# Two-layer state-space, attention and expert kernel: attention scores issued in single-head units, 71 instead of 72 expert blocks, and edits at the block borders

## The diff under test

Four things change.

1. `BLOCKS0` is 71 instead of 72: 64 full blocks and at most seven more partly filled ones. The loops over blocks get an odd last block.
2. Attention on TensorE: key-major and query-major scores are both cut into single-head units. For each key block there are four slots; a slot waits for one key-major bank, and alternates the matmuls of the key-major unit of head h with those of the query-major unit of head 1 - h. The query-major work runs 10 units ahead instead of 8. ScalarE's wait is for one unit.
3. Attention elsewhere: the copy of the output bank moves from VectorE to ScalarE, the negation and split of the maxima from VectorE to GpSimd, the maxima get two buffers, the stacks of pair p + 3 are loaded once pair p - 1 is done (before: those of p + 4 once p is done).
4. At stage borders: the shared expert's weights are loaded, split and waited for in four column parts; the bias wait in GpSimd's loop comes later; the one-hot products of the second routing move from VectorE to GpSimd and their matmuls are spread otherwise, so that the slot table is finished inside the q and k stage; the stores of q and k change their order; the semaphores between layers are cleared by five engines and not by one.

The core of the diff:

```diff
-BLOCKS0 = 2 * NT + E
+BLOCKS0 = 2 * NT + E - 1
+assert BLOCKS0 % 2 == 1
...
     def __exit__(self, *error):
         if error[0] is None and self.clear:
             with self.nc.Block() as block:
+                sems = self.memory.semaphores
+
                 @block.sync
                 def _(sp):
-                    for s in self.memory.semaphores:
+                    for s in sems[0::5]:
                         sp.sem_clear(s)
+
+                @block.gpsimd
+                def _(pool):
+                    for s in sems[1::5]:
+                        pool.sem_clear(s)
+
+                @block.tensor
+                def _(pe):
+                    for s in sems[2::5]:
+                        pe.sem_clear(s)
+
...
@@ -915,11 +950,15 @@
                     turn_hidden(i - 1, 1 - s, before)
                     up(i, s, turn)
                     down(i - 1, 1 - s, before)
-            turn_hidden(BLOCKS0 - 2, 0, 0)
-            up(BLOCKS0 - 1, 1, 0)
-            down(BLOCKS0 - 2, 0, 0)
-            turn_hidden(BLOCKS0 - 1, 1, 0)
-            down(BLOCKS0 - 1, 1, 0)
+            turn_rows(BLOCKS0 - 1, 0, BLOCKS0 // 2)
+            turn_hidden(BLOCKS0 - 3, 0, 0)
+            up(BLOCKS0 - 2, 1, 0)
+            down(BLOCKS0 - 3, 0, 0)
+            turn_hidden(BLOCKS0 - 2, 1, 0)
+            up(BLOCKS0 - 1, 0, 0)
+            down(BLOCKS0 - 2, 1, 0)
+            turn_hidden(BLOCKS0 - 1, 0, 0)
+            down(BLOCKS0 - 1, 0, 0)
 
         @block.scalar
         def _(act):
...
@@ -975,13 +1017,15 @@
                 for i, s in ((j * 2 + 1, 1), (j * 2 + 2, 0)):
                     turned(i - 1, 1 - s, j)
                     gated(i, s, j)
-            turned(BLOCKS0 - 2, 0, 0)
-            gated(BLOCKS0 - 1, 1, 0)
-            turned(BLOCKS0 - 1, 1, 0)
+            turned(BLOCKS0 - 3, 0, 0)
+            gated(BLOCKS0 - 2, 1, 0)
+            turned(BLOCKS0 - 2, 1, 0)
+            gated(BLOCKS0 - 1, 0, 0)
+            turned(BLOCKS0 - 1, 0, 0)
 
 
...
@@ -1104,6 +1149,12 @@
 
         @block.gpsimd
         def _(pool):
+            for i in range(NC // W):
+                s, cols = i % 2, slice(i * W, (i + 1) * W)
+                pool.wait_ge(blocks_hot, i + 1)
+                nc.gpsimd.tensor_scalar(placed[s][:, :, 0, :], hot_block[s][:], const["part_no"], None, ALU.mult)
+                nc.gpsimd.tensor_tensor(placed[s][:, :, 1, :], hot_block[s][:], spread(const["tile_no1"][:, cols], 2, [P, W, NB]),
+                                        ALU.mult).then_inc(hot_ready, 1)
             pool.wait_ge(token_ready, 1)
             for s in range(XN):
                 pool.wait_ge(xn_stored[s], stored(NT // XN - 1))
...
                     nc.tensor.matmul(ps_total, const["ones"], OHb[:], start=True, stop=True).then_inc(rank_done, 1)
-                if n == PLACE_FROM - 1:
+                if n == PLACE_FROM - 2:
                     pe.wait_ge(totals_read, 1)
                     nc.tensor.matmul(ps_table, const["ones"], zeros[:], start=True, stop=False)
-                if n >= PLACE_FROM and (n - PLACE_FROM) % 2 == 0 and (n - PLACE_FROM) // 2 < NC // W:
-                    place((n - PLACE_FROM) // 2)
-            nc.tensor.matmul(ps_table, const["ones"], zeros[:], start=False, stop=True).then_inc(table_done, 1)
+                if n in PLACES:
+                    place(PLACES.index(n))
+                if n == PLACES[-1]:
+                    nc.tensor.matmul(ps_table, const["ones"], zeros[:], start=False, stop=True).then_inc(table_done, 1)
 
         @block.scalar
         def _(act):
...
@@ -1349,7 +1398,7 @@
 TG = NT // G1
 
 
-LEAD = 8
+LEAD = 10
 SCORE_BANKS = (4, 5, 7)
 EXP_BASE = 4
 STACK_LOADS = 16 * 13
...
@@ -1497,15 +1547,15 @@
 
             for s in range(2):
                 sp.sem_inc(o_stored[s], STORES)
-            for p in range(1, RING):
+            for p in range(1, RING - 1):
                 load(p, p)
                 if p == 1:
                     maxima(0, 0)
 
             def body(p, s):
                 maxima(p + 1, (s + 1) % RING)
-                sp.wait_ge(pv_done, p * QT + QT + 2)
-                load(p + RING, s)
+                sp.wait_ge(pv_done, p * QT + 2)
+                load(p + RING - 1, (s + RING - 1) % RING)
                 store(p, s)
 
             def load_rows(b):
...
@@ -1596,6 +1651,15 @@
                     last = nc.gpsimd.tensor_copy(vs[s][:, h, :, 0:HD], v[:, bass.ds((p // (HEADS // 2)) * QT, QT), bass.ds(col, HD)])
                 last.then_inc(v_ready, 1)
 
+            def negate(p):
+                pool.wait_ge(topmost_ready, p + 1)
+                if p > 0:
+                    pool.wait_ge(turned, p)
+                nc.gpsimd.tensor_scalar(negated[:], topmost[:], -1.0, None, ALU.mult)
+                nc.gpsimd.tensor_scalar(neg[:, :, 0, :], topmost[:], -1.0, None, ALU.mult).then_inc(high_ready, 1)
+                pool.wait_ge(high_ready, p + 1)
...
@@ -1616,8 +1680,17 @@
                 if more:
                     pool.wait_ge(pv_done, p * QT + 2)
                     stage(p + 1, (s + 1) % 2)
-
-            over_pairs(pool, body)
+                    negate(p + 1)
+
+            negate(0)
+            for p in range(PAIRS):
+                body(p, p % RING, p // RING, PAIRS - 1 - p)
+
+        def unit_of(u):
+
+            qb, n = u // 2, u % 2
+            kb = (qb - LEAD // 2) % QT
+            return qb, (qb // 4 + kb // 4 + n) % 2
 
         def first_ranges(qb, half):
 
@@ -1627,7 +1700,7 @@
                 out.append((0, lo, min(cut, hi)))
             if max(cut, lo) < hi:
                 out.append((1, max(cut, lo), hi))
-            return out
+            return out[::-1]
 
         def second_ranges(kb, half):
...
-            def first(p, s, u):
-
-                qb, half = u // 2, u % 2
-                pe.wait_ge(s1_read, reusable(p * UNITS + u))
-                for n, (side, a, b) in enumerate(first_ranges(qb, half)):
-                    for h in range(2):
-                        tile = head_rows(h, 0, FIRST_ROWS)
-                        last = T.matmul(ps[:, 2 * half + h, a - half * 512:b - half * 512], qs[s][tile, qb * P:(qb + 1) * P].bitcast(F22),
-                                        ks[s][tile, side, a:b].bitcast(F22), start=n == 0, stop=True, skip_group_check=True)
-                if half == qb // 4:
-                    for part_no in range(2):
-                        for h in range(2):
-                            tile = head_rows(h, 0, ROW_TILE)
-                            after = slice(part_no * ROW_TILE, P)
-                            last = T.matmul(ps[:, 2 * half + h, qb % 4 * P + after.start:qb % 4 * P + P], tri_q[tile, part_no, :],
-                                            tri_k[s][tile, part_no, after], start=False, stop=True, skip_group_check=True)
-                last.then_inc(s1_done, 1)
+            def query_major(p, u, h, step):
+
+                s, (qb, half) = p % RING, unit_of(u)
+                bank = ps[:, 2 * (u % 2) + h, :]
+                ranges, diagonal = first_ranges(qb, half), half == qb // 4
+                if step < len(ranges):
+                    side, a, b = ranges[step]
+                    tile = head_rows(h, 0, FIRST_ROWS)
+                    mm = T.matmul(bank[:, a - half * 512:b - half * 512], qs[s][tile, qb * P:(qb + 1) * P].bitcast(F22),
+                                  ks[s][tile, side, a:b].bitcast(F22), start=step == 0, stop=True, skip_group_check=True)
+                elif diagonal and step >= 2:
+                    tile = head_rows(h, 0, ROW_TILE)
+                    at, after = qb % 4 * P, slice((step - 2) * ROW_TILE, P)
+                    mm = T.matmul(bank[:, at + after.start:at + P], tri_q[tile, step - 2, :], tri_k[s][tile, step - 2, after],
+                                  start=False, stop=True, skip_group_check=True)
+                if h == 0 and step == (3 if diagonal else len(ranges) - 1):
+                    mm.then_inc(s1_done, 1)
 
             def score_free(p, u):
 
                 before = u - 3 if u >= 3 else (-2, -1, -3)[u]
                 return p * SCORES + before + 1 + EXP_BASE
 
-            def second(p, s, kb, half):
-
-                u = (kb * 2 + half) * 2
-                banks = [SCORE_BANKS[(u + h) % 3] for h in range(2)]
-                pe.wait_ge(exp_ready, score_free(p, u + 1))
-                for n, (side, a, b) in enumerate(second_ranges(kb, half)):
-                    for h in range(2):
-                        tile = head_rows(h)
-                        last = T.matmul(ps[:, banks[h], a - half * 512:b - half * 512], ks[s][tile, side, kb * P:(kb + 1) * P].bitcast(F22),
-                                        qs[s][tile, a:b].bitcast(F22), start=n == 0, stop=True, skip_group_check=True)
-                if half == kb // 4:
-                    for part_no in range(2):
-                        for h in range(2):
-                            tile = head_rows(h, 0, ROW_TILE)
```

(180 more changed lines are left out.)

47 lines of the change are left out of this document (21 added, 26 removed).

## The computation

```python
x = L0_attn_x                                   # (4, 1024, 256)
xn = _layernorm(x)
x = x + _L0_attn_ref(xn, ...) + _L0_ffn_ref(xn, ...)
xn = _layernorm(x)
x = x + _L1_attn_ref(xn, ...) + _L1_ffn_ref(xn, ...)

# _L0_ffn_ref
out = shared                                    # one expert for all tokens
for e in range(8):                              # cw: scores of the two chosen experts, else 0
    out = out + cw[..., e:e + 1] * (silu(x @ Wg[e].T) * (x @ Wu[e].T) @ Wd[e].T)

# _L1_attn_ref, n_heads = 16, head_dim = 16
scores = einsum("bqhd,bkhd->bhqk", q, k) / 4 + slopes * -abs(pos_k - pos_q)
out = einsum("bhqk,bkhd->bqhd", softmax(scores), v).reshape(B, L, D) @ Wout + bout
```

## Baseline

| | |
|---|---|
| median of 3 runs | 1832.44 us |
| the profiled execution | 1829.11 us, span 1827.3 us |
| TensorE matmul / weight load busy | 1661.8 us (91%) / 1012.8 us |
| VectorE / ScalarE / GpSimd busy | 1157.3 / 850.8 / 316.1 us |
| mean granted clock | 0.964 |
| DMA | 168.08 MB, 92 GB/s |

### Profiler output for the unedited kernel

One profiled execution on the slowest core, in us unless ns is written; L12 is line 12 of the kernel. 1 busy time (PEld: TensorE's weight loads), 2 busy tenths in 40 slices (PEclk: granted clock), 3 DMA queues, 4 the chain that ended last, 5 costly groups with the idle time before them and its releaser, 6 DMA issues. The chain is left out here.

```text
span 1827.3 us, 35244 instructions
## 1 busy us (share of the span) xinstructions
PE 1661.8 (91%) x11344; PEld 1012.8 (55%) x11345; DVE 1157.3 (63%) x1711; ACT 850.8 (47%) x1613; POOL 316.1 (17%) x512
## 2 busy tenths in 40 slices
PE   5897999999997999697899799999999999998988
PEld 5564666666664789443899444444444444444435
DVE  5762222222222577585656779999999999998963
ACT  3411222222222332342444067777777777776771
POOL 0002222222222343001730101111111111111100
PEclk9998999999998999798899689999999999999999
DMA  5621111111112121366653444444344444445523
GB/s 177 236 75 32 43 46 46 46 46 43 46 43 79 51 60 55 105 244 228 164 169 114 75 76 79 79 78 78 79 78 79 78 78 78 78 89 97 127 82 122
DMA packets 107181, 168.08 MB, mean 92 GB/s; under 512 B 22949, under 2 KB 70309, under 8 KB 106701
## 3 DMA queue, kind: packets, MB, share of 16 engines
q1 hardware_dynamic: 89100, 132.52, 28.2%
q0 software_dynamic: 10560, 28.85, 6.6%
q10 hardware_dynamic: 7424, 5.35, 0.9%
HBM read 119.59 MB, written 46.55 MB: 91 GB/s over the span
## 5 line engine op out<-in xcount | busy, mean ns | idle before, releaser
L1760 ACT ACTIVATE prob<-ps_attn 128x512 f32<-128x512 f32 x1024 | 555.8, 595 | 236.4 <-PE ps_attn L1686 161.5
L1790 DVE TENSOR_REDUCE top<-ps_attn 128x2 f32<-128x1024 f32 x512 | 601.1, 1218 | 67.0 <-PE ps_attn L1662 36.1
L1679 PE MATMUL ps_attn<-q_stack,k_stack 54*128 54x512 f32 (+3 forms) x1408 | 261.3, 412 | 40.9 <-ACT prob L1760 17.7
L1679 PEld LDWEIGHTS ps_attn<-q_stack,k_stack 54*128 54x128 f32 x1408 | 119.2, 186 | 307.9 <-ACT prob L1760 262.5
L1699 PE MATMUL ps_attn<-prob,v_stage 128*32 128x512 f32 x2048 | 276.3, 612 | 2.6 <-DVE o_stage L1840 2.6
L1655 PE MATMUL ps_attn<-k_stack,q_stack 52*128 52x512 f32 (+3 forms) x1408 | 218.1, 387 | 18.8 <-DVE top L1790 6.4
L966 DVE TENSOR_TENSOR hidden<-silu,ps_routed 128x512 f32<-128x512 f32 x72 | 49.5, 687 | 217.0 <-PE ps_routed L894 217.0
L1655 PEld LDWEIGHTS ps_attn<-k_stack,q_stack 52*128 52x128 f32 x1408 | 130.8, 195 | 41.9 <-DVE top L1790 22.9
L894 PE MATMUL ps_routed<-wg,rows_t 128*128 x288 | 137.5, 600 | 0.9 <-ACT rows_t L933 0.5
L903 PE MATMUL ps_routed<-wd,hidden_t 128*128 x576 | 136.2, 379 | 1.0 <-DVE hidden_t L971 1.0
L894 PE MATMUL ps_routed<-wu,rows_t 128*128 x288 | 135.8, 594 | 0.0
(11 more groups left out here) (289 smaller groups left out, 2450.1 us busy)
## 6 DMA issues: line engine op xcount, KB each, us to landing
k_stack<-k_dram SPq DMA_DIRECT2D x192, 128.0 KB
y_rows_dram<-y_rows SPq DMA_DIRECT2D x72, 128.0 KB, 1.7
xn_rows_dram<-xn_stage SPq DMA_DIRECT2D x64, 128.0 KB, 1.7
wi_raw<-in_wi SPq DMA_DIRECT2D x8, 1024.0 KB, 5.3
wo_raw<-in_wo SPq DMA_DIRECT2D x8, 1024.0 KB, 7.8
q_dram<-qk_part SPq DMA_DIRECT2D x16, 512.0 KB, 2.8
k_dram<-qk_part SPq DMA_DIRECT2D x16, 512.0 KB, 3.8
q_stack<-q_dram SPq DMA_DIRECT2D x64, 128.0 KB
```

The lines of the kernel that those rows point to most:

```text
L1679: last = T.matmul(ps[:, banks[h], a - half * 512:b - half * 512], ks[s][tile, side, kb * P:(kb + 1) * P].bitcast(F22), qs[s][tile, a:b].bi ...
L1760: nc.scalar.activation(prob[kb % 2][:, c, :], ps[:, SCORE_BANKS[u % 3], :], ACT.Exp, scale=UNIT[c % 2]).then_inc(exp_ready, 1)
L1790: V.reduce_max(top[:, half, :, qb], ps[:, 2 * half:2 * half + 2, :], AX.X).then_inc(s1_read, 1)
```

## A guess before measuring

Attention was to set most of the gain, with VectorE next and SyncE's loop about as long as the 20.8 us pair; 56 us from attention, 5.7 from the block and 5 from borders gave about 67 us: 1766 us, range 1738 to 1800.

## On the chip

New time over old: 1.0461, so slower.

The changed kernel takes 1917.62 us in the median (1915.67 to 1921.05, 4 runs), the kernel before 1833.2 us: a ratio of 1.0461, 95% interval 1.0441 to 1.0481. It is 84 us slower; forecast were 67 us less.

The account below looks back on a forecast made before the run.

Parts of the forecast that it names:

- this loop: In attention, SyncE issues maxima, then stack loads, then query-major scores need them; about as long as a pair, some 20 to 21 us.
- The prediction's other side: In attention, the strongest case for a slower kernel: a pair could take 23.2 us, the kernel 1840 us; chance of slower 0.03.
- late stacks: In attention, stacks may arrive late since they are prefetched one pair less deep; a pair could then take 23.2 us.
- Its other reason: On TensorE in attention, slots pairing ranges of unequal length may serialize matmuls that ran side by side; 23.2 us a pair.
- 1.8 us off a pair: In attention, a pair falls from 22.6 to 20.8 us; over 31 pairs that is 56 us.
- VectorE next: In attention, VectorE was expected to limit next, with about 19.8 us a pair after copy and negations move away.
- single-head slots would take waits out of TensorE's busy time: In attention, TensorE's busy share holds drains waiting for banks; single-head slots keep both halves of its rows fed across them.
- a period of 20.8 us: In attention, the forecast time of one pair of heads, 1.8 us less than the 22.6 us before.
- 5.7 us for the block: In layer 0, where TensorE is completely full, dropping one block saves 5.7 us, all on the path.
- 5 us for the borders: At stage borders, the edits overlap work with idle stretches; an estimated 5 us together, with the least behind it.

## Review

### Why the prediction was wrong

**The main cause.** The changed kernel is 84 us slower because its stack loads come too late and stand in a loop with the turn of the maxima. With the loads alone put back to where they were before the change it took 1806.6 us instead of 1917.6. With only VectorE's turn moved ahead of the two reductions of its key block it took 1836.0 us, in one run. The late loads alone, in the kernel before, cost 17 us, all of it in the last five pairs. So it takes both: loads that follow the maxima and that the very next pair needs, and a turn that is queued on VectorE behind reductions made from those loads. With a lead of ten these reductions fall into the turn's key block; that is read from the code, and no run changed the lead alone.

**The size of the loop was the step that failed.** The prediction named this loop (SyncE issues the maxima, then the loads of the stacks, then the scores that need them) and put it at 20 to 21 us. It measured 25.2 us in the trace:

| part of the loop | us |
|---|---|
| landing to the end of the turn (1400.5 to 1404.2) | 3.7 |
| eight issues of maxima, to the first load (to 1409.6) | 5.4 |
| issues of the 13 loads, until the last (to 1416.4) | 6.8 |
| last issue to landing | 9.35 |

The prediction gave no terms for its 20 to 21 us. The only landing that it quoted is the 3.71 us of the maxima's transfers of 2 KB each; with it in the last row the table adds up to 19.6 us, so the landing is the likely term that was too small. The stacks come in transfers of 48 to 128 KB, and the last one, of 64 KB, landed after 9.35 us. The kernel before had such a landing in its own chain, once, at the start of attention:

```profile
1047.86 14.10 DMA tri_by_key<-in_tri_by_key
```

A loop of 25.2 us is longer than the pair of 22.6 us from which the forecast started, and so it sets the period: the forecast of a faster kernel does not survive this term.

**The risk had been named, but too small and too unlikely.** The prediction's other side was a pair of 23.2 us and 1840 us, with late stacks as one of its two reasons, and a chance of 0.03. The distances averaged 26.54 us. Its other reason, that matmuls of unequal length on the two halves of the rows run one after the other, did not come about as a net loss: the same slots with the loads in time took 1806.6 us, against 1816.2 us with attention as before.

**Where the 102 us of attention lie.** A steady pair lost 2.3 us against the kernel before (25.2 and 22.86 us) and 3.3 us against what the slots take when nothing is late (21.9 us). The first 26 distances average 25.5 us instead of 23.1, which is 61.5 us; the last five hold the other 40.4 us.

TensorE's clock has a share in the first part. Stretches of the changed kernel (busy time of TensorE, of its weight loads, VectorE, ScalarE, GpSimd; then granted clock, DMA share, GB/s), the wait and what follows it:

```profile
1422.90:1425.70 2.80, 0.00 (x0) 0.00 (x0) 0.46 (x2) 0.00 (x0) 1.31 (x6) 1.00 0.12 45
1425.70:1428.50 2.80, 2.75 (x24) 1.38 (x28) 1.61 (x2) 2.06 (x4) 1.62 (x2) 0.77 0.20 56
```

After 3.23 us without a matmul the granted clock of the next 2.8 us was 0.77, so part of them ran at 1.2 and not at 2.4 GHz. The length of the wait does not order it: the wait of the pair before, 2.01 us, was followed by 1.00, and that of the pair after, only 1.74 us, by 0.54 over 3.4 us. The Trainium skill, page "TensorE: Matmul & The Clock Gate", section "HAM oscillation — how this bites in real kernels", describes how waits for a transfer make the array restart at half rate each time; this trace agrees in direction, with 0.91 to 0.94 over 200 us of attention against 0.98 to 1.00 before, but not for every wait. What it cost was not taken apart by a run, and it is small: most of the loop is issues and transfers. From the landing at 1425.7 us to the next it took 25.1 us, from the one at 1450.8 us, where the low clock fell on the very scores that the turn waits for, 26.1 us.

The larger part of the last five pairs' loss comes from transfers and waits that stand ahead of a pair's stacks. Issues of SyncE in the changed kernel:

```profile
1725.04 5.24 SPq L1537 DMA_DIRECT2D q_stack<-neg_top_t  x8
1730.32 1.29 SPq L1568 DMA_DIRECT2D wi_raw<-r_dram  x2
...
1737.72 0.35 SPq L1440 DMA_DIRECT2D tri_by_key<-in_tri_by_key  x1
1762.13 5.24 SPq L1537 DMA_DIRECT2D q_stack<-neg_top_t  x8
1767.42 1.29 SPq L1568 DMA_DIRECT2D wo_raw<-r_dram  x2
...
1798.72 5.24 SPq L1537 DMA_DIRECT2D q_stack<-neg_top_t  x8
```

These two pairs lasted 37.1 and 36.6 us: two transfers of the softmax inverses, 512 KB each (into the buffers `wi_raw` and `wo_raw`), are issued ahead of the stacks, which landed 19.93 and 19.34 us after their last issue. 11.9 and 11.4 us above 25.2, they hold 23 us of the loss. The same transfers stood in the same place before the change; there the issues of maxima at 1666.01, 1688.93 and 1712.86 us are 22.9 and 23.9 us apart, since no pair needed its stacks so soon. The pair ahead of these two was the longest, 38.6 us from 1686.43 to 1725.04 us, against 28.1 us before the change: there SyncE stands still until VectorE has divided for the first inverses and issues the stacks only at 1704.68 us.

**The gain of the slots was real and half as large as forecast.** The prediction took 1.8 us off a pair, with VectorE next at 19.8 us of work. With loads in time and the stores moved out of SyncE's way, a steady pair took 21.92 us, and 22.85 us with attention as before and the same order of stores: 0.93 us, for the slots, the longer lead and the work moved off VectorE together. Over all 31 distances it was 0.67 us on average (23.26 to 22.60), and in the whole 18 us (1797.8 against 1815.9 us). VectorE had the work that was forecast, 180.8 of 200 us or 19.8 us a pair, but never became the bound. TensorE did, as far as the profile shows: it was busy 197.37 of 200 us, which is 21.6 us of the 21.92, and its scores and values are the chain (the key-major scores and the values alone are 68% of it). It had needed as much before the change, 21.4 us a pair by the prediction's own numbers (189.19 of 200 us, 22.6 us a pair). The step that failed here is that single-head slots would take waits out of TensorE's busy time: a period of 20.8 us lies below that busy time, and it did not shrink. What was idle on TensorE, 10.8 of 200 us or 1.2 us a pair, is all that could be closed. The ends of matmuls are modelled in the profile, so how much of this busy time is work stays open.

**A part of this gain was hidden behind a second loop.** With the loads put back alone, a pair was bound by SyncE's order of issues (maxima, loads, stores, 22.6 us around); moving the stores behind the maxima took off 9 more us (1806.6 to 1797.8; 7 us when each is held against the kernel before as it ran beside it, 1832.3 and 1830.9 us). The same move gave nothing in attention as before (1816.2 and 1815.9 us), where a pair takes 22.85 us in any case.

**Blocks and borders were forecast well, a little low.** The sum had 5.7 us for the block and 5 us for the borders. With attention put back as before the kernel took 1816.2 us, 16 us less than the kernel before. The last rows of layer 0 are transposed 8.7 us earlier (564.3 to 555.6), 3.3 us of which are the earlier first gather (149.3 to 146.0), which leaves 5.4 for the block. The first tokens of layer 1's experts are fetched 18 us earlier (854.0 to 835.9), 8.7 of them from layer 0 and the rest since the slot table is finished inside the q and k stage, and of this the first attention scores keep 13.8 us (1016.1 to 1002.3). In the changed kernel attention's loss outweighed it.

### What to carry to other kernels

Before a prefetch is made later or shallower, follow it around: from the event that frees the issue, through everything ahead of it in the issuing queue, the landing that transfers of this kind show in the trace (9.35 us here, not the 3.71 us of small ones), and the first use, back to the event. If that sum is longer than the period of the loop, the transfer sets the period, and if the event is itself queued behind a use of the transfer, no other engine can run ahead of it.

Hold a forecast period against the busy time that every engine needs for it, the busiest first: 20.8 us a pair was forecast where TensorE's own row gave 21.4 us of work. If that busy time is said to hold waits, name the row that shows them.

An engine that issues 29 transfers a pair (8 of maxima, 13 of stacks, 8 stores) is a resource with an order; small urgent transfers go ahead of stores that nobody waits for. Of a change with many parts, price the quiet ones too: here blocks, borders and slots all gained, and the moment at which the stacks are loaded cost more than they gave.

### What the runs showed that had not been expected

- The last stack load lands 9.35 us after its issue in a steady pair, though the DMA engines are busy only 0.39 of the time from 1300 to 1500 us; their share is 0.88 from 1411.5 to 1417.0 us, while the loads are issued, and 0.49 in the 5.9 us after that. Why the landing takes so long stays open.
- The last stack load lands 19 to 20 us after its issue when two transfers of inverses of 512 KB each are issued ahead of the stacks, in three kernels alike (19.93 us in the changed kernel, 19.93 us with late loads in the kernel before, 19.76 us with the turn moved ahead).
- One line of order on VectorE, the turn ahead of two reductions, is worth 82 us when it opens a loop (1917.6 us, and 1836.0 us in the one run with it).
- With matmuls cut into single-head units, one of the key-major and one of the query-major kind at a time on the two halves of the rows, a key block takes 2.74 us instead of 2.86 on average (21.92 and 22.85 us a pair, each with loads in time and stores behind the maxima, over eight key blocks), although the ranges that run side by side differ in length. The lead and the work moved off VectorE differ between these two kernels as well.
